# First rows of a fused attention kernel: who evicts, scales and normalises, and in what order

**Trace summary.** One profiled execution on the slowest core, in us unless ns is written; L12 is line 12 of the kernel. 1 busy time (PEld: TensorE's weight loads), 2 busy tenths in 40 slices (PEclk: granted clock), 3 DMA queues, 4 the chain that ended last, 5 costly groups with the idle time before them and its releaser, 6 DMA issues.

```text
span 885.8 us, 14478 instructions
## 1 busy us (share of the span) xinstructions
PE 821.8 (93%) x4936; PEld 697.8 (79%) x4936; DVE 662.3 (75%) x1571; ACT 518.4 (59%) x1193; POOL 474.3 (54%) x805
## 2 busy tenths in 40 slices
PE   3586999998999989999998899999999999999998
PEld 2465888887888878887887787988888878777787
DVE  7887988889887988889887893755554667877533
ACT  5876967787677976787664545433322334555322
POOL 3489659678585986857955565731100026760000
PEclk9797999999999999999999899999999999999999
DMA  7000120012101030002001310261100010200001
GB/s 230 13 1 1 48 60 1 1 37 60 49 1 36 13 96 1 1 1 65 1 25 48 125 49 13 84 214 54 31 1 1 1 43 12 61 1 1 1 1 48
DMA packets 24746, 33.92 MB, mean 38 GB/s; under 512 B 3328, under 2 KB 17472, under 8 KB 24544
## 3 DMA queue, kind: packets, MB, share of 16 engines
q1 hardware_dynamic: 23168, 29.22, 10.6%
q10 hardware_dynamic: 1504, 3.77, 1.2%
HBM read 31.93 MB, written 1.05 MB: 37 GB/s over the span
## 4 chain that ended last, share of the span: by engine, by line
PE 69%; DVE 18%; ACT 6%; issue 3%; POOL 2%; DMA 0%; ACTq 0%; DVEq 0%
PE PS L750 18%; PE PS L828 9%; PE PS L706 6%; PE PS L614 5%; PE PS L680 4%; PE PS L642 3%; PE PS L929 3%; DVE st L1576 3%; PE PS L884 2%; PE PS L652 2%; DVE cat L1482 2%; PE PS L633 2%; PE PS L663 2%; PE PS L919 2%; PE PS L690 1%
## 5 line engine op out<-in xcount | busy, mean ns | idle before, releaser
L2137 POOL TENSOR_SCALAR raw<-raw,mvq,rsq 128x128 f32<-128x128 f32 x320 | 190.7, 613 | 16.1 <-DVE mvq L1621 14.6
L750 PE MATMUL PS<-xq,WH 128*128 128x512 f32 x480 | 151.4, 397 | 0.0
L750 PEld LDWEIGHTS PS<-xq,WH 128*128 128x128 f32 x480 | 88.0, 190 | 17.2 <-issue 0.8
L614 PE MATMUL PS<-WH,xq 128*128 128x256 f32 (+1 forms) x256 | 89.3, 367 | 12.0 <-DVE xq L1482 8.7
L750 PE MATMUL PS<-xq,WL 128*128 128x512 f32 x240 | 94.2, 393 | 0.0
L614 PE MATMUL PS<-WL,xq 128*128 128x256 f32 (+1 forms) x256 | 84.7, 349 | 0.0
L1077 ACT ACTIVATE P<-PS,sm 128x256 f32<-128x256 f32 x128 | 60.6, 490 | 36.6 <-DVE sm L1646 36.5
L828 PE MATMUL PS<-xq,m_hh 128*128 128x256 f32 x384 | 75.8, 297 | 1.1 <-DVE m_hl L1935 0.6
L1576 DVE BATCH_NORM_STATS2 st<-raw 128x6 f32<-128x128 f32 x320 | 71.9, 277 | 1.8 <-ACT vr L1049 1.8
L706 PE MATMUL PS<-PH,cat 128*128 128x256 f32 x256 | 65.9, 296 | 7.9 <-DVE cat L1482 7.9
L680 PE MATMUL PS<-PT,vr 128*128 128x256 f32 x256 | 67.2, 385 | 1.0 <-ACT PT L971 1.0
(11 more groups left out here) (302 smaller groups left out, 2233.4 us busy)
## 6 DMA issues: line engine op xcount, KB each, us to landing
wst<-in_wgu SPq DMA_DIRECT2D x24, 256.0 KB, 2.6
wst<-in_wall SPq DMA_DIRECT2D x18, 256.0 KB, 3.1
dst<-in_wdn SPq DMA_DIRECT2D x24, 128.0 KB, 2.5
wst<-in_wkvx SPq DMA_DIRECT2D x8, 256.0 KB, 3.0
m_pre<-in_wo ACTq DMA_DIRECT2D x1, 2048.0 KB, 8.3
wst<-in_fgu SPq DMA_DIRECT2D x6, 256.0 KB, 2.7
P<-in_wall SPq DMA_DIRECT2D x5, 256.0 KB, 7.4
l_KZ<-in_wproj SPq DMA_DIRECT2D x4, 256.0 KB, 4.2
```

What stands on the lines that cost most here:

```text
L614: t = e.matmul(PS[:, b, o:o + n], xq[s][:, k, c * 128:(c + 1) * 128], W[:, k, w0:w0 + n], start=(k == 0 and i == 0), stop=(k == 1 and i == 1))
L750: t = e.matmul(PS[:, b, :], W[wi][:, gu, k, :], a[:, k, cols], start=(n == 0), stop=(n == 5))
L2137: t = e.tensor_scalar(v, v, mvq[:, par, n, 0:1], rsq[:, par, n:n + 1], ALU.add, ALU.mult)
```

**Starting point.**

- median of 3 runs: 887.88 us (886.86 to 888.75)
- the profiled execution: 887.72 us, its span 885.8 us
- TensorE matmul (PE) busy: 821.8 us, 93% of the span
- VectorE (DVE): 662.3 us, 75%
- ScalarE (ACT): 518.4 us, 59%
- GpSimd (POOL): 474.3 us, 54%
- TensorE busy in 55 to 60, 65 to 70 and 70 to 75 us: 2.25, 2.10 and 1.68 of 5 us
- TensorE busy in 100 to 120 us: 19.33 of 20 us

**Task.**

```python
q = _ln(_fp8_linear_pertensor(ln_out, wq, ...).reshape(b, s, g, hpg, d), qln_w, qln_b)
k = _ln(_fp8_linear_pertensor(ln_out, wk, ...).reshape(b, s, g, d), kln_w, kln_b)
v = _fp8_linear_pertensor(ln_out, wv, ...)
core = _gqa(q, k, v)
qx = _ln(_fp8_linear_pertensor(ln_out, wqx, ...), qxln_w, qxln_b)
kx, vx = jnp.split(jnp.einsum('bsi,oi->bso', cond, w_kv_x), 2, axis=-1)
kx = _ln(kx.reshape(b, sc, g, d), kxln_w, kxln_b)
xout = _gqa(qx, kx, vx)
```

**Patch.** On ScalarE the evictions of rows 0 and 1 come earlier, and it scales four heads (0 to 3) of step 0 itself, with a factor and an offset (`dmq`, the product of mean and root) that VectorE computes in one more operation. GpSimd does the cross keys' norm ahead of the heads of steps 0 and 1, and six heads of step 0 instead of ten; VectorE's statistics of the cross keys are interleaved with `quantise(2)` instead of `quantise(4)`. Two of the three transposes of pairs of heads ahead of the loop come directly behind part 2 of rows 2 and 3 in the orders of TensorE and ScalarE.

```diff
+NORMED_A = (0, 1, 2, 3)
@@ attention_order
     do("vx", 0)
-    for q in range(2):
+    for c in range(2, 4):
+        do("p1", 0, c, PARTS[0])
+    for j in range(2):
+        do("p2", 0, P2ORDER[j])
+    for q in range(1, 3):
         for c in range(2, 4):
             do("p1", 0, c, PARTS[q])
-    for c in range(2, 4):
-        do("p1", 0, c, PARTS[2])
-    for j in range(3):
-        do("p2", 0, P2ORDER[j])
+    do("p2", 0, P2ORDER[2])
@@ TensorE, p2
-                w.wait_ge(scaled_q.sem, scaled_q.at[s, 2 * j + 1])
+                if s == 0 and j < 2:
+                    w.wait_ge(scaled_a.sem, scaled_a.at[2 * j + 1])
+                else:
+                    w.wait_ge(scaled_q.sem, scaled_q.at[s, 2 * j + 1])
@@ ScalarE
+            def norm_a():
+                w.wait_ge(rooted_q, 1)
+                for h in NORMED_A:
+                    for ci in range(2):
+                        v, n = raw[:, ci, h * 128:(h + 1) * 128], ci * 10 + h
+                        t = e.activation(v, v, ACT.Identity, scale=rsq[:, 0, n:n + 1], bias=dmq[:, n:n + 1])
+                    t.then_inc(scaled_a.sem, 1)
...
             take_kx(0)
+            for c in range(2):
+                take_p1(0, c, PARTS[0])
             centre(1)
             load_w(0, 2)
+            div(2)
             load_w(0, 3)
             for c in range(2):
-                take_p1(0, c, PARTS[0])
-            div(2)
+                take_p1(0, c, PARTS[1])
             centre(2)
-            for c in range(2):
-                take_p1(0, c, PARTS[1])
             div(3)
...
             take_vx(0)
-            for q in range(2):
-                for c in range(2, 4):
-                    take_p1(0, c, PARTS[q])
+            norm_a()
+            for c in range(2, 4):
+                take_p1(0, c, PARTS[0])
+            for j in range(2):
+                take_p2(0, P2ORDER[j])
+            for c in range(2, 4):
+                take_p1(0, c, PARTS[1])
             div(5)
             for c in range(2, 4):
                 take_p1(0, c, PARTS[2])
-            for j in range(3):
-                take_p2(0, P2ORDER[j])
+            take_p2(0, P2ORDER[2])
@@ VectorE, begin_q
+                if s:
+                    w.wait_ge(scaled_a.sem, scaled_a.at[NORMED_A[-1]])
                 e.tensor_tensor(dmq[:], six[:, :, 1], six[:, :, 4], ALU.subtract).then_inc(dv.sem, 1)
...
                     e.tensor_scalar(m, m, -0.5, None, ALU.mult).then_inc(roots.sem, 1)
+                    if s == 0:
+                        w.wait_ge(roots.sem, roots.at[0])
+                        e.tensor_tensor(dmq[:], m, y, ALU.mult).then_inc(rooted_q, 1)
@@ VectorE, order
-            weave(quantise(2))
+            weave(quantise(2), stats_x(0))
             weave(chain(*[lambda c=c, q=q: stats(0, c, PARTS[q]) for q in (1, 2) for c in (0, 1)], lambda: begin_q(0)))
             weave(quantise(3))
-            weave(stats_x(0), chain(*[lambda c=c: stats(0, c, PARTS[0]) for c in (2, 3)]), quantise(4))
+            weave(chain(*[lambda c=c: stats(0, c, PARTS[0]) for c in (2, 3)]), quantise(4))
@@ GpSimd, norm_q and order
                 for h in NORMED:
+                    if s == 0 and h in NORMED_A:
+                        continue
...
+            norm_x(0)
             norm_q(0)
             norm_q(1)
-            norm_x(0)
```

More of the change, by code:

```diff
@@ L477, in program @@
         roots_x = count("roots_x", range(4))
-        scaled_q = count("scaled_q", [(s, h) for s in range(STEPS) for h in NORMED])
+        scaled_q = count("scaled_q", [(s, h) for s in range(STEPS) for h in NORMED if s or h not in NORMED_A])
+        scaled_a, rooted_q = count("scaled_a", NORMED_A), sem("rooted_q")
         scaled_x = count("scaled_x", range(4))
```

**Forecast.** In the first rows GpSimd was taken to bound the chain, with VectorE the next limit and TensorE not yet. Gains of 5.0 + 1.0 + 0.5 = 6.5 us, less 0.5 us, gave 881.9 us, range 877.5 to 886.8 us.

**Effect.** New time over old: 0.9972, so close to no change.

The changed kernel took 885.65 us (median of 11 runs, 884.31 to 886.87) against 887.99 us for the kernel before (11 runs beside it, 886.86 to 890.01): ratio 0.9972, 95% interval 0.9963 to 0.9981, that is 2.3 us less. The direction is the forecast one and the time lies in the range given, but the gain is well under half of the forecast 6 us.

What follows compares the result with a forecast made beforehand.

Steps and rivals of the forecast that it cites:

- The keys' wait: First rows, cross unit of step 0: with TensorE's wait gone, VectorE's subtraction and maximum begin at 73.8, not 78.76: 5.0 us.
- The clock behind the removed wait: Up to 78 us: TensorE's half-clock work runs at full clock, some 1.5 us, partly hidden behind VectorE; counted 1.0 us.
- Early evictions and root: First step: the earlier eviction and root were worth 0.5 us.
- ScalarE's four heads: Eight small activations, about 2.5 us, where ScalarE waited 4.04 us; GpSimd's 12.89 us shorten by about 5, step 1's scaling unmoved.
- VectorE and GpSimd together: The two engines running together more gives back 0.5 us of the gain.
- What is gained stays: Behind the first step TensorE is over 95% busy, so the 6.5 us gained there is kept.
- The strongest way to the other side: Early transposes wait for GpSimd; step 1's root comes 6 to 8 us later, kernel 890 us; slower by over 0.2%: 0.07.

**Why the forecast had the direction right and the size wrong.**

The main cause of the outcome: the change removes TensorE's 5.17 us wait for the normalised cross keys, which GpSimd used to finish at 73.2 us, and this brings VectorE's work of the cross unit of step 0 5.3 us nearer to the unit ahead of it (the maxima of the two were 12.28 us apart before and 6.94 after). 0.8 us more is gained by 97 us. More than half of the sum is lost again, 2.2 us at TensorE's half clock behind a gap ahead of the gain, which the change made longer, and 1.4 us behind the gain. With 44 transposes that nothing reads put into that gap, which held the clock, putting the keys' norm back to its old place cost 5.6 us (888.59 against 883.00 us on one chip), and with the norm there the kernel was level with the kernel before (ratio 0.9995, 0.9983 to 1.0007). So with the clock held in this gap, the keys' norm is all of the gain that can be measured.

Point by point:

- **The keys' wait, forecast 5.0 us:** right. The forecast took VectorE's end of the fourth softmax as the next limit, so that the maximum of the cross unit would follow it directly. After the change it does: no idle time stands ahead of it at 75.58 us. Measured 5.34 us: the 4.96 us that VectorE had idled, and 0.38 us by which its own work ahead of them became shorter (6.94 us for 7.32).
- **The clock behind the removed wait, forecast 1.0 us:** the size is near, the place is not. The granted clock in 70 to 77 us rose from 0.52 to 1.00, yet from the start of the keys' transposes to the maximum of the cross unit it took 5.44 us in both kernels (73.32 to 78.76 and 70.14 to 75.58 us). In the changed kernel TensorE had the scores ready at 75.20 us, but VectorE was still at its own work until 75.58, so that the higher clock gained nothing there. Of the 0.80 us gained by 97 us, 0.67 lie between the maximum of the cross unit and the third maximum of step 1 (15.72 us before, 15.05 after), where the kernel before had one more fall of the clock (0.63 in 84 to 88 us) and the changed kernel had none. Two traces with the keys' norm first have such a fall too (0.50 in 77 to 80 us and 0.64 in 80 to 84 us), and take 15.6 us; one with the norm last has none, and takes 15.0. So this gain goes with the fall and not with the removed wait, and that these two traces differ in it is partly luck.
- **Early evictions and root, forecast 0.5 us:** this is the step that failed, and with it the sum; in place of this gain 2.16 us were lost. The root of step 1 came at 53.06 us in both kernels. TensorE's order now has the transposes of the first heads ahead of the projections of rows 2 and 3; it idled 5.57 us for GpSimd's first heads, and the projections began at 41.33 us against 41.26 us, although their input was ready 0.4 us earlier. What TensorE did gain, it gained ahead of VectorE, which was no nearer to the next input: it had done its work by 52 us instead of 55 and then idled 5.67 us instead of 2.79 for a quantisation that ended at 57.6 us in both. There the clock fell to 0.54 in 55 to 62 us, and VectorE's maximum of the fourth softmax came 2.16 us later than before the change. The forecast counted the clock behind the wait that went, and not behind the gap that grew. With the clock held by the 44 transposes the kernel took 883.71 us (ratio 0.9942), and on one chip with the changed kernel 883.00 against 885.81 us. With the early transposes alone put back behind the projections the gap was 2.69 us and the kernel took 884.63 us (ratio 0.9953, against 0.9972 for the changed kernel, with intervals that overlap); in its traced execution the clock fell all the same, to 0.79, and 1.65 us were lost. So the long gap comes from the early transposes, but a short one does not always keep the clock.
- **ScalarE's four heads, forecast to fit in and not to bring step 1 forward:** right. The eight activations took 3.19 us against 2.5 estimated, and GpSimd's 12.89 us became 9.01, by 3.9 and not 5 us, without effect: it then waited 7.45 us for the root. With ten heads on GpSimd and only the keys' part changed, the stretch that holds the gain was the same 6.94 us.
- **VectorE and GpSimd together, forecast a loss of 0.5 us:** right in kind, too small. One 20-element VectorE instruction took 1.21 us instead of 0.18 beside GpSimd's 512-wide subtraction, and 1.42 us were lost between the maxima at 97 and 103 us. All six traces with the keys' norm first have one such stall of 1.21 to 1.28 us there, also that with only the keys' part changed; the four with the norm last have none. So this loss came with the removed wait, which moved VectorE's work beside GpSimd's.
- **"What is gained stays":** right behind 103 us; the shift is 2.56 us there and 2.71 us at 389 us.
- **The strongest way to the other side, step 1's root 6 to 8 us late and 890 us:** its first half came true, as TensorE did wait 5.57 us for GpSimd's first heads. But it had waited 5.92 us for quantised rows at this place before, and the root of step 1 did not move.

The sum by the traces: 5.34 + 0.80 - 2.16 - 1.42 = 2.56 us at 103 us, against 6.0 forecast; the medians give 2.3 us.

What stays open: how much the rest of the change gains by itself. With only the keys' norm put back the kernel took 0.29% less than the one before in one comparison and 0.11% (0.00 to 0.21%) in another. With the keys' part alone it took 0.21% less (0.06 to 0.35%), or 1.9 us, under the 3.4 us by which its traced execution led at 389 us. Where the clock falls differs between executions of one kernel, and these differences are of its size.

**What to carry to other kernels.**

Work brought forward on an engine pays only if the next thing that it waits for comes forward too; otherwise its idle time is gathered into one longer gap, and on TensorE the half clock behind a gap of 5.6 to 5.7 us cost 1.4 to 2.2 us in four traces. Before counting on a removed wait, list TensorE's gaps after the change as well as those before, and see which one grows. To measure what a clock fall costs, fill the gap with transposes that nothing reads: here this small edit left the start of the next projection where it was, within 0.2 us.

**What the runs showed of the hardware.**

- The clock falls of the same program differ between executions. With idle times of 2.7 to 2.8 us ahead of the projection at 58 us, the clock was 1.00 in 55 to 62 us in two kernels and 0.79 in a third; with 5.6 to 5.7 us it fell in all four traces. From the maximum of the first softmax of step 0 to that of the fourth it took 13.3 to 13.4 us in all five traces at clock 1.00 there, and 14.7 to 15.5 us in the five with a fall. The Trainium skill, "TensorE: Matmul & The Clock Gate", section "What's actually happening", says that the point of a transition varies with the phase in which the work lands; the traces show that it varies, and nothing in them says why.
- A low clock can hide a contention. With the keys' norm last, TensorE's delay of 2 us moved VectorE's quantisation off GpSimd's Newton steps (4.2 us instead of 6.0), so that the wait for the keys shrank to 2.01 us; with the clock held it was 4.90 us, and the kernel was no faster for the held clock (ratio 0.9995, against 0.9971 and 0.9989 without).
- A 20-element VectorE instruction waited for the whole of a 512-wide GpSimd instruction that had begun 0.09 us ahead of it: 1.21 us for 0.18. In another execution it was another 20-element instruction, 1.28 us, that began 0.04 us behind GpSimd's.
